# Graph attention and a top-2 expert layer on one core: place and gate written a chunk ahead, hidden units on the partitions, later sums, four heads first

## What was changed

- The place and the gate of chunk s + 1 are written before the sends of chunk s are issued; the chunks are divided 9, 1 + 8, 1 + 5 over three halves instead of 9, 1 + 9, 1 + 4.
- The up-projection is done as four matmuls with 128 columns of the weights as the stationary operand, so that hidden units lie on the partitions. ScalarE copies the expert's 512 weight columns to a buffer of fixed address for this. The two transposes of the hidden units and their copy go away, and the down-projection stands one tile nearer (`DOWN` 2).
- Results of the first twelve halves are loaded one per tile at tiles 148 to 159, and summed at steps 142 and later; they are stored behind the last load of rows.
- The first half's first pass takes heads 0 to 3 of all four query tiles, then heads 4 to 7; `adj` tiles 4 to 7 are loaded once the first packs have arrived; chunk 3 of the first split moves from GpSimd to VectorE.

```diff
@@ -48,12 +48,13 @@
 LEAD = (52, 54, 58, 60, 62, 63)
 ROUTE_A = 2 * SPLIT + 1
 
-SENDS = (range(0, 0), range(0, 9)), (range(9, 10), range(10, 19)), (range(19, 20), range(20, 24))
-
-XRING, YRING, LOADED, UP, DOWN = 12, 28, 8, 1, 3
+SENDS = (range(0, 0), range(0, 9)), (range(9, 10), range(10, 18)), (range(18, 19), range(19, 24))
+
+XRING, YRING, LOADED, UP, DOWN = 12, 28, 8, 1, 2
 KH = HID // P
 Y_SEMS = 4
 SEND_FROM, SEND_EVERY = 38, 2
+RESULTS_AT = 24
 RESULTS = 4
 GATES_AT = 24
 
@@ -141,6 +142,13 @@
         yield n + 2, LEAD.index(u)
 
 
+def first_tile(n, i):
+
+    if n == 0:
+        return i % (U1 // 2) // HPG, i // (U1 // 2) * HPG + i % HPG
+    return i // H, i % H
+
+
 class Order:
 
 
@@ -280,9 +288,8 @@
 
         cut = lambda at, size: room[:, at:at + size]
         xT = [cut(p * P, P) for p in range(2)]
-        silu = [cut(2 * P + p * HID, HID) for p in range(2)]
-        hidden = [cut(2 * P + (2 + p) * HID, HID) for p in range(2)]
-        hT = [cut(2 * P + (4 + p) * HID, HID) for p in range(2)]
+        hidden = [cut(2 * P + p * HID, HID) for p in range(2)]
+        w_up = [cut(2 * P + 2 * HID + p * 2 * HID, 2 * HID) for p in range(2)]
         y = cut(MASKS * SLOT + PACK, YRING * (D + 1)).rearrange("p (r c) -> p r c", r=YRING)
         results = cut(MASKS * SLOT + 3 * PACK, RESULTS * 2 * QPH * D).rearrange("p (r j t d) -> p r j t d", r=RESULTS, j=2, t=QPH)
         last_results = cut(SLOT, 2 * groups[1].graphs * 2 * QPH * D)\
...
...
@@ -542,6 +561,7 @@
             for c in range(CHUNKS):
                 store_parts(c)
             load_first(sp, 0)
+            sp.wait_ge(packs_loaded, 16 * LOADS)
             for tile in range(4, 8):
                 load_adj(tile)
             for b in range(2, B):
@@ -591,15 +610,13 @@
                 if n == XRING + 19:
                     store_xn2(HALVES - 1)
                     load_late(HALVES - 1)
-                at = n - (slots[0] + XRING + 12)
-                if at >= 0 and at % 2 == 0 and at // 2 < OWN:
-                    load_results(at // 2)
-                if at >= 9 and at % 2 == 1 and (at - 9) // 2 < OWN:
-                    store_out(stored)
-                    stored += 1
+                if 0 <= n - (slots[0] + XRING + RESULTS_AT) < OWN:
+                    load_results(n - (slots[0] + XRING + RESULTS_AT))
+            for c in range(OWN):
+                store_out(c)
             for c in range(OWN, HALVES):
                 load_last_results(c)
-            for c in range(stored, HALVES):
+            for c in range(OWN, HALVES):
                 store_out(c)
             sp.wait_ge(out_stored, 16 * HALVES)
 
@@ -659,21 +676,27 @@
                     nc.gpsimd.tensor_scalar(xn2[:, q, :], t.x2[:, QPH * c + q, :], meanvar2[:, q, 0:1], rstd2[:, q:q + 1],
                                             ALU.subtract, ALU.mult).then_inc(xn2_done, 1)
 
-            def send(s):
-
-                if s >= SENT:
-                    return
+            def label(s):
+
                 if s == 0:
-                    pool.wait_ge(routed, 1)
                     pool.wait_ge(gate_step, 5)
-                    pool.wait_ge(t.zeroed, 32)
-                if s >= STAGED:
-                    pool.wait_ge(scattered[s % STAGED], 16 * 2 * PER * (s // STAGED))
                 pool.wait_ge(staged_loaded[s % STAGED], 16 * 2 * (s // STAGED + 1))
                 tile = groups[0].tile0 + PER * s
                 nc.gpsimd.tensor_copy(staged_ids[:, s % STAGED, :, :, D], t.place[:, tile:tile + PER, :]).then_inc(labelled, 1)
                 nc.gpsimd.tensor_copy(staged[:, s % STAGED, :, :, D + 1], t.gate[:, tile:tile + PER, :]).then_inc(labelled, 1)
+
+            def send(s):
+
+                if s >= SENT:
+                    return
+                if s == 0:
+                    label(0)
+                    pool.wait_ge(routed, 1)
+                    pool.wait_ge(t.zeroed, 32)
+                if s + 1 < SENT:
+                    label(s + 1)
                 pool.wait_ge(labelled, 2 * s + 2)
+                tile = groups[0].tile0 + PER * s
                 for q in range(PER):
                     for j in range(2):
                         pool.indirect_dma_start(groups[0].xs_dram[:, :],
@@ -684,8 +707,7 @@
             deviation(pool, 0)
             make_mask(0, 0)
             make_mask(0, 1)
-            for c in range(1, CHUNKS, 2):
-                split(pool, c)
+            split(pool, 1)
             deviation(pool, 1)
             make_mask(0, 2)
             make_mask(0, 3)
@@ -813,12 +835,12 @@
                 last.then_inc(pv_done, 1)
 
             def first_pass(n, i):
-                qt, h = i // H, i % H
+                qt, h = first_tile(n, i)
                 b2, tile = n // 2 % 2, n % 2 * QPH + qt
                 k = order.first["tile", n, i]
                 if n == 0 and i == 0:
                     pe.wait_ge(packs_begun, 16 * LOADS)
-                if n % 2 == 0 and i == (HPG if n == 0 else 0):
+                if n % 2 == 0 and i == (U1 // 2 if n == 0 else 0):
                     pe.wait_ge(packs_loaded, 16 * LOADS * (n // 2 + 1))
                 if k >= S1_SLOTS:
                     pe.wait_ge(s1_free, k - S1_SLOTS + 1)
...
@@ -982,45 +992,38 @@
             def up(n):
                 p = n % 2
                 pe.wait_ge(xrT_done, n + 1)
+                pe.wait_ge(w_placed, n + 1)
                 if n > 1:
                     pe.wait_ge(hidden_done, n - 1)
-                nc.tensor.matmul(h_ps[p], xT[p], w12[:, expert[n], :], start=True, stop=True).then_inc(h_done, 1)
-
-            def turn_hidden(n):
+                for k in range(2 * KH):
+                    last = nc.tensor.matmul(h_ps[p][:, k * P:(k + 1) * P], w_up[p][:, k * P:(k + 1) * P], xT[p],
+                                            start=True, stop=True)
+                last.then_inc(h_done, 1)
+
+            def down(n):
                 p = n % 2
                 pe.wait_ge(hidden_done, n + 1)
                 if n > 1:
-                    pe.wait_ge(hT_done, n - 1)
-                for k in range(KH):
-                    last = nc.tensor.transpose(t_ps[p][:, k * P:(k + 1) * P], hidden[p][:, k * P:(k + 1) * P], t.ident[:, :])
-                last.then_inc(turned, 1)
-
-            def down(n):
-                p = n % 2
-                pe.wait_ge(hT_done, n + 1)
-                if n > 1:
                     pe.wait_ge(y_scaled, 2 * (n - 1))
                 for k in range(KH):
-                    last = nc.tensor.matmul(y_ps[p], hT[p][:, k * P:(k + 1) * P], w3_sb[:, expert[n], k, :],
+                    last = nc.tensor.matmul(y_ps[p], hidden[p][:, k * P:(k + 1) * P], w3_sb[:, expert[n], k, :],
                                             start=(k == 0), stop=(k == KH - 1))
                 last.then_inc(y_done, 1)
 
 
             pe.wait_ge(drained, order.loop)
             pe.wait_ge(s1_free, len(order.first))
-            pe.wait_ge(weights_loaded, 16 * 3 * E // 4)
-            load_expert_numbers(0)
+            pe.wait_ge(weights_loaded, WEIGHTS)
+            load_expert_numbers(pe, mybir.EngineType.PE, expert, 0)
             for i in range(EXPERT_TILES + DOWN):
                 if i % LOADED == LOADED // 2 and i + LOADED // 2 < EXPERT_TILES:
-                    load_expert_numbers(i + LOADED // 2)
+                    load_expert_numbers(pe, mybir.EngineType.PE, expert, i + LOADED // 2)
                 if 0 <= i - UP < EXPERT_TILES:
                     up(i - UP)
                 if i < EXPERT_TILES:
                     turn_rows(i)
                 if 0 <= i - DOWN < EXPERT_TILES:
                     down(i - DOWN)
-                if 0 <= i - 2 < EXPERT_TILES:
-                    turn_hidden(i - 2)
                 for stage, a in ring_beside(i):
                     beside(stage, a)
 
@@ -1129,28 +1132,35 @@
                     act.wait_ge(h_done, n - 1)
                 nc.scalar.activation(xT[p], x_ps, ACT.Copy).then_inc(xrT_done, 1)
 
+            expert = {}
+
+            def copy_weights(n):
+
+                p = n % 2
+                if n > 1:
+                    act.wait_ge(h_done, n - 1)
+                nc.scalar.activation(w_up[p], w12[:, expert[n], :], ACT.Copy).then_inc(w_placed, 1)
+
             def gate_up(n):
                 p = n % 2
                 act.wait_ge(h_done, n + 1)
                 if n > 1:
-                    act.wait_ge(hidden_done, n - 1)
-                nc.scalar.activation(silu[p], h_ps[p][:, 0:HID], ACT.Silu).then_inc(silu_done, 1)
-
-            def copy_hidden(n):
-                p = n % 2
-                act.wait_ge(turned, n + 1)
-                if n > 1:
                     act.wait_ge(y_done, n - 1)
-                nc.scalar.activation(hT[p], t_ps[p], ACT.Copy).then_inc(hT_done, 1)
+                nc.scalar.activation(hidden[p], h_ps[p][:, 0:HID], ACT.Silu).then_inc(silu_done, 1)
 
             copy_out(HALVES - 1, 1)
```

(63 more changed lines are left out.)

## The computation

```python
def reference(x, adj, L0_gnn_Wq, ..., L0_ffn_w3):     # x (8, 1024, 128), adj (8, 1024, 1024)
    ...
        q = (node_features @ Wq).reshape(b, n, h, d).transpose(0, 2, 1, 3)      # 8 heads of 16; k, v likewise
        scores = jnp.einsum('bhqd,bhkd->bhqk', q, k) / jnp.sqrt(jnp.float32(d))
        scores = jnp.where(adjacency_matrix[:, None, :, :] > 0, scores, jnp.float32(-1000000000.0))
        w = jax.nn.softmax(scores, axis=-1)
        ctx = jnp.einsum('bhqk,bhkd->bhqd', w, v)
        return ctx.transpose(0, 2, 1, 3).reshape(b, n, h * d) @ Wo + bo
    ...
        probs = jax.nn.softmax(jnp.einsum('bsd,de->bse', x, gate_w) + gate_b, axis=-1)   # 16 experts
        top_probs, top_idx = jax.lax.top_k(probs, 2)
        top_probs = top_probs / jnp.sum(top_probs, axis=-1, keepdims=True)
        dispatch = jnp.sum(jax.nn.one_hot(top_idx, n_experts, dtype=x.dtype) * top_probs[..., None], axis=-2)
        hidden = jax.nn.silu(jnp.einsum('bsd,edh->bseh', x, w1)) * jnp.einsum('bsd,edh->bseh', x, w2)   # h = 256
        expert_out = jnp.einsum('bseh,eho->bseo', hidden, w3)
        return jnp.einsum('bseo,bse->bso', expert_out, dispatch)
    x = x + _L0_gnn_ref(_layernorm(x, axis=-1), adj, ...)
    x = x + _L0_ffn_ref(_layernorm(x, axis=-1), ...)
    return x
```

## The kernel as it stood

| what | value |
|---|---|
| time, median of 3 runs | 1518.71 us (1516.72 to 1518.97) |
| profiled execution: time, span | 1515.54 us, 1513.8 us |
| mean granted TensorE clock | 0.966 |
| busy share: PE, DVE, ACT, POOL | 91%, 62%, 56%, 52% |
| share of the chain that ended last: PE, DVE, POOL, DMA | 77%, 6%, 6%, 5% |
| up-projection L987, one of two passes | 637 ns, 320 passes |
| transposes of the hidden units L995, one | 278 ns, 320 |
| weight load of 128x128 f32, L1004 | 194 ns |
| copy of rows L1130, silu L1137, copy of hidden L1144 on ACT | 277, 378, 384 ns |
| one result's indirect DMA, L743 on POOL | 975 ns, 160 |

### One profiled run, no edit

How to read it: one execution, slowest core, us unless ns; L and a number is a source line. 1 busy time by engine, 2 the same in 40 slices (tenths; PEclk the granted TensorE clock), 3 DMA queues, 4 the chain that set the end, 5 groups by cost and what they waited for, 6 DMA issues and landing times.

```text
span 1513.8 us, 30053 instructions
## 1 busy us (share of the span) xinstructions
PE 1374.8 (91%) x10472; PEld 756.9 (50%) x10472; DVE 935.0 (62%) x2252; ACT 843.4 (56%) x1712; POOL 791.0 (52%) x710
## 2 busy tenths in 40 slices
PE   2479999999999999999999999999995999999664
PEld 1134555555555555455555545544552666666442
DVE  4577766767676777767677776787610454444343
ACT  1425666666666666666666656655673555555322
POOL 7523653355356236534623753527777467777333
PEclk8779999999999999999999999999998999999997
DMA  6988217114511712361171227103462333332454
GB/s 161 205 308 161 57 62 119 41 55 84 102 31 66 122 36 67 69 110 36 56 113 57 66 58 123 36 15 98 136 191 90 106 99 90 91 86 72 138 164 119
DMA packets 136227, 147.49 MB, mean 97 GB/s; under 512 B 13511, under 2 KB 104274, under 8 KB 136080
## 3 DMA queue, kind: packets, MB, share of 16 engines
q1 hardware_dynamic: 125904, 127.06, 35.5%
q0 software_dynamic: 9216, 16.94, 3.3%
q10 hardware_dynamic: 960, 1.57, 0.7%
HBM read 96.98 MB, written 50.63 MB: 98 GB/s over the span
## 4 chain that ended last, share of the span: by engine, by line
PE 77%; DVE 6%; POOL 6%; DMA 5%; issue 4%; SPq 1%; ACT 1%; ACTq 0%; DVEq 0%; POOLq 0%
PE pv_ps L811 15%; PE st_ps L793 14%; PE st_ps L797 13%; PE s_ps L826 13%; PE s_ps L987 8%; PE st_ps L1004 4%; DMA room<-ytok_dram 3%; DVE dump L1171 2%; PE s_ps L995 2%; PE st_ps L891 1%; POOL xs_dram L679 1%; POOL xn L659 1%; DMA room<-parts_dram 1%; PE st_ps L980 1%; PE st_ps L861 1%
## 5 line engine op out<-in xcount | busy, mean ns | idle before, releaser
L1171 DVE CUSTOM_DVE_ANT_0 dump<-s_ps,room 128x1024 bf16<-128x1024 f32 x512 | 621.5, 1223 | 297.1 <-PE s_ps L826 237.7
L1041 ACT ACTIVATE hold<-st_ps 128x512 f32<-128x512 f32 x1024 | 579.5, 597 | 326.7 <-PE st_ps L797 326.7
L637 POOL TENSOR_SCALAR room<-adj_in 128x1024 bf16<-128x1024 int32 x64 | 232.3, 3630 | 369.0 <-issue 193.1
L797 PEld LDWEIGHTS st_ps<-identb,room 128*128 128x128 bf16 x4096 | 317.6, 98 | 175.7 <-issue 11.3
L793 PE MATMUL st_ps<-room 120*128 120x512 bf16 x1024 | 394.1, 385 | 8.2 <-ACT area L1096 5.6
L797 PE MATMUL st_ps<-identb,room 128*128 128x128 bf16 x4096 | 398.2, 219 | 0.0
L826 PE MATMUL s_ps<-room 96*128 96x512 bf16 x1024 | 311.7, 386 | 45.5 <-DMA room<-parts_dram 31.3
L811 PE MATMUL pv_ps<-hold 128*32 128x512 f32 x2048 | 275.9, 606 | 0.0
L793 PEld LDWEIGHTS st_ps<-room 120*128 120x128 bf16 x1024 | 100.2, 98 | 271.0 <-ACT hold L1041 196.4
L743 POOL DMA_INDIRECT ytok_dram<-room x160 | 155.9, 975 | 116.7 <-DVE room L1421 71.2
L987 PE MATMUL s_ps<-room 128*128 x320 | 177.6, 637 | 2.4 <-ACT room L1130 1.0
(11 more groups left out here) (142 smaller groups left out, 1184.3 us busy)
## 6 DMA issues: line engine op xcount, KB each, us to landing
adj_in<-in_adj_dram SPq DMA_DIRECT2D x64, 512.0 KB, 3.7
room<-parts_dram SPq DMA_DIRECT2D x84, 256.0 KB, 14.4
parts_dram<-area SPq DMA_DIRECT2D x32, 384.0 KB, 2.6
hold<-xs_dram SPq DMA_DIRECT2D x160, 65.0 KB, 1.9
room<-ytok_dram SPq DMA_DIRECT2D x32, 256.0 KB, 3.1
xs_dram<-wide SPq DMA_DIRECT2D x1, 7280.0 KB, 22.4
adj_in<-xn_dram SPq DMA_DIRECT2D x48, 128.0 KB
room<-in_L_ffn_w_dram SPq DMA_DIRECT2D x12, 512.0 KB, 4.9
```

Of the source, the lines that this page charges most:

```text
L637: nc.gpsimd.tensor_scalar(mask[:, mask_slot(n), q, :], adj_in[:, tile % ADJ_RING, :], 0.0, MASKED, ALU.is_le, ALU.mult).then_inc(mask_done, 1)
L797: last = nc.tensor.matmul(out[:, qt * P:(qt + 1) * P], mask[:, mask_slot(n), qt, kt * P:(kt + 1) * P], t.identb[:, :], start=False, stop=( ...
L1041: nc.scalar.activation(probs[:, u % P_RING, :], src, ACT.Exp, scale=SCALE).then_inc(drained, 1)
L1171: nc.vector.tensor_tensor_reduce(out=dump[:, k % 2, :], in0=s1_ps[:, k % S1_SLOTS, :], in1=mask[:, mask_slot(n), qt, :], scale=1.0, scalar ...
```

## Expected

TensorE was taken to set the pace of the steady expert tiles, with GpSimd limiting the gain. The terms 15 + 36 - 5 + 6 + 3 = 55 us lead from 1518.7 to about 1463 us, range 1442 to 1488.

## Measured

New time over old: 0.967, so faster.

The change takes 1468.28 us (median of 4, 1465.63 to 1471.06) against 1518.84 us for the kernel before in the same comparison: ratio 0.967, 95% interval 0.965 to 0.969, 50.6 us by medians. The profiled execution took 1471.06 us, the longest of the four, with a span of 1469.3 us and a mean granted clock of 0.968. The profiled execution before took 1515.54 us, less than its median, so the two spans differ by 44.5 us only.

A forecast was written before the change was run, and what follows sets the result against it.

The forecast's parts named there:

- Results: Late expert tiles, 1402 to 1478 us: twelve result loads take 76 us for 24 tiles, which need 38; 36 us gained.
- Stores moved to the end: End of the kernel: the result stores that move there give back about 5 us of the gain.
- Shorter tile: Steady expert tiles on TensorE: without hidden transposes, 1.57 us per tile instead of 1.69, 15 us over 125 tiles.
- Weight passes that don't overlap: Up-projection: eight weight passes at 194 ns take 1.55 instead of 0.92 us, ending near 1540 us; chance of slower 0.03.
- Start: Kernel start: four heads of all tiles first fill TensorE's 4.4 us packs wait; VectorE splits add 1 to 2: 6 us.
- Sends: Sends before the experts: place and gate written ahead save some 0.3 us per chunk, but attention ends nearly together: 3 us.
- GpSimd, named as the limit of the gain: Expert stage: GpSimd's 192 sends at 1.25 us each take 240 us, close to the 251 us of the tiles.

## Looking back

### Why the prediction was right, and where its steps were off

The forecast was 1463 us in a range of 1442 to 1488, and the kernel takes 1468.3 us. The main cause of the gain was named: the loads of finished results. Before the change VectorE stood 43.1 us in twelve waits for them, because each sum stood one tile step behind its own load; with only the sums moved six steps later in the kernel before, and no load or store moved, it took 1481.1 us, 36.5 us less. That the total came so near is in part luck, since the terms beside it erred in opposite ways: the tile and the sends were put too high, the price of the later stores was not there.

- *Results, forecast as 36 us from the new schedule of their loads, sums and stores.* The size was right: from the 124th tile to the last the kernel gained 35.6 us, and the new schedule alone in the kernel before took 1480.7 us, 36.0 us less. The step that was off is the attribution to the schedule alone. Two parts of the change each lengthen the lead of a load over its sum. With the old schedule put back into the kernel after, it took 1478.4 us, only 10.1 us more and with 12.6 us of those waits; with the down-projection back at three steps as well it took 1505.9 us, with 43.1 us of them. So bringing the down-projection one step nearer, for which the forecast had no term, is worth 27.5 us here under the old schedule.
- *Stores moved to the end, forecast as 5 us lost.* Not so: from the last up-projection to the end it took 21.9 us instead of 24.3. The stores were issued from 1440.23 us, while the last sends and sums still ran; the last results were loaded from 1455.38 us, right behind the last send.
- *Shorter tile, forecast as 1.57 us and 15 us in all.* A tile takes 1.63 us, and 123 tiles gained 9.5 us. The transposes went (0.21 us), but the up-projection in eight passes takes 1.00 us instead of 0.92, and the down-projection no longer covers the copy of the rows, which costs 0.08 us more (0.53 instead of 0.45 us to what follows). The nearer down-projection is no part of the gain: with it back at three steps, and the old schedule, the same 123 tiles took 207.4 us, 2.0 us less than in the kernel after.
- *Weight passes that don't overlap, forecast as the way to 1540 us.* The forecast's tile of 2.1 us would give 1529 us over its 125 tiles and 1548 us over all 160, so 1540 does not come out of its terms. They overlap: eight loads take 0.97 us together, 111 ns apart behind a first one of 192 ns (0.97 less 0.19, over 7). The Trainium skill, on the page "TensorE: Matmul & The Clock Gate", in "LDWEIGHTS (loading the stationary operand)", gives the number of columns over 1.2 in ns, an estimate of 107 ns for 128 columns by that page; this spacing comes near it, for float32. Its section "Step-by-step: what each phase is for" says that weight loads are pulled ahead of matmuls in flight; the trace agrees as far as loads and matmuls overlap: eight of each start at 1302.67 us, and the loads end after 0.97 us, the matmuls after 1.16.
- *Start, forecast as 6 us from filling a wait of TensorE with other heads and from splits moved to VectorE.* With the start put back the kernel took 1473.3 us, 5.0 us more, near the forecast. How much of it reaches the experts is open in the traces, which are of one execution each: scoring began 4.9 us earlier than before, and one half of 512 tokens later 1.0 us were left, with a wait of TensorE in between, 2.83 us for the packs of the second graph, which were asked for 6.2 us later. The first up-projection starts 1.1 us later with the start put back.
- *Sends, forecast as 3 us from writing place and gate a chunk ahead.* Nothing was gained: with the sends put back the kernel took 1467.0 us, no different within its interval. The step that failed is that the sends and the attention end at nearly the same moment. TensorE waited 9.7 us for the first rows sent before the change, and 14.8 us after it. Writing a chunk's labels ahead needs its rows staged one chunk earlier, and they often weren't there: GpSimd waited 5.7 us for them in six waits. What held these rows up, the three staging buffers or the weight loads in the same queue, is not shown.
- *GpSimd, named as the limit of the gain.* It had 40 instructions in 50 us before and after, but it was done 1.3 us behind the last scaling (last send at 1452.37 us, last scaled rows at 1451.0), so it had caught up; no run tested it as a limit.

Of the 44.5 us between the two profiles, 35.6 are the results, 9.5 the tile, 2.4 the tail, and 3.0 are lost ahead of the first tile. Some 1.5 of the 35.6 belong to the shorter tile: with the new schedule alone that stretch took 62.2 us, in the kernel after 60.7.

### What to carry to other kernels

An engine that takes its work in program order pays for nearly the whole load when the consumer stands right behind the event that lets the load be issued; count the steps between them, and give them more time than issue and landing take (here 3.6 us of waiting for a load on average at one step of about 1.7 us, 1.1 us at two, none at seven). A buffer that is freed one step earlier can matter most for a load that merely stands behind it in the queue. Before adding up parts of a change, ask which of them mend the same wait: here either of two parts took away most of one wait without the other, so their gains don't add up.

### What the runs showed of the hardware

ScalarE's copy of 128x512 float32 from SBUF to SBUF takes 632 ns, 35 ns more than its pass over a 128x512 tile from PSUM (597 ns, L1044 after the change, an exponential). The Trainium skill, on the page "Perfetto Trace Analysis", in "Optimizing Scalar/DVE Operations", gives some 93 ns of overhead for ScalarE on SBUF and 51 on PSUM, as engine-busy times. The two rows agree with the direction; they don't test the size, since they are profiled lengths and of different functions.

TensorE's granted clock fell where it idled most. By window (PE, PEld, DVE, ACT, POOL, clock, DMA share, GB/s), from 1402 to 1452 us before the change, with the old results and the farther down-projection, and after the change:

```profile
1402.00:1452.00 50.00, 31.34 (x142) 19.58 (x140) 20.77 (x62) 14.85 (x48) 16.50 (x17) 0.93 0.50 146
```

```profile
1402.00:1452.00 50.00, 31.62 (x208) 29.77 (x208) 21.56 (x64) 18.87 (x49) 19.05 (x20) 0.86 0.50 146
```

```profile
1402.00:1452.00 50.00, 46.53 (x365) 42.45 (x363) 36.25 (x113) 29.05 (x82) 36.05 (x35) 1.00 0.81 235
```

Where TensorE waited for VectorE it was busy 31 us of 50 and had 0.93 and 0.86 of the full clock on average, so parts of the stretch at the lower level of 1.2 GHz; where the waits were gone it kept 2.4 GHz throughout, with the DMA engines busier than in the two others (0.81 against 0.50). With the old schedule alone put back, and so with shorter waits, it was busy 41 us of these 50 and kept 2.4 GHz too.
